# Mixture-of-experts kernel: smaller weight transfers without a gate, rows numbered by partition, expert 1's low parts made in pieces

## What was changed

Six things change. The weights of experts 2 and 3 are loaded by transfers of at most 512 columns (before: 1024, 1792 and 1280 columns), and the wait for slot 1's rows in the queue of loads is gone. Rows in DRAM are numbered so that a partition holds neighbouring rows, so the stores of the conditioned rows and the loads at the end move longer runs; the loads at the end become four, by half, instead of eight. GpSimd sends five batches of rows ahead of the three gathers instead of six. On VectorE the third piece of expert 0 moves ahead of slot 0's low rows, expert 1's low parts are made in five parts spread over items 0 to 2 with the rest in item 3 (before: 1024 columns ahead of item 0, 1792 in item 0, the rest in item 2), and the destinations are worked out in item 5 instead of item 1. TensorE therefore waits, in slot 1, for the first two parts and then for the other three by a new semaphore, and for the whole of expert 1 only ahead of slot 1's first down product. What else depends on the numbering of the rows (the shares of the last two slots, the list of tokens) follows it, and is left out of the diff below with the declarations.

```diff
...
 TILES = TOKENS // P
 PAIRS = EXPERTS // 2
 TOP = 2
+IN_HALF = TILES // HALVES
...
 HI_PIECES = [PIECES[0], PIECES[1], slice(DOWN_AT, HI_COLS)]
-RAW_LOADS = [16, 16, 48]
+SMALL = 512
 PK_A = 0
 PK_W = PK_A + KC * P
...
 GATHERED = 3
-EARLY_TILES = 3
+EARLY_SENDS = 5
 LATE_SLOTS = (1, GATHERED + 1)
 FIRST_TILES = 4
...
         stage_in = [sem(f"stage_in{k}") for k in range(len(PIECES))]
         raw_low_in = [sem(f"raw_low_in{k}") for k in range(len(PIECES))]
         raw_free = [sem(f"raw_free{k}") for k in range(len(PIECES) - 1)]
+        second_ready = sem("second_ready")
         w_ready = sem("w_ready")
         whi_step = sem("whi_step")
         ring_free = sem("ring_free")
...
         def turned_at(s):
             return 2 if s + 1 in LATE_SLOTS else 1
+        def transfers_of(e, k):
+            cols = PIECES[k]
+            step = SMALL if STAGED < e <= STAGED_LOW else cols.stop - cols.start
+            return [slice(at, min(at + step, cols.stop)) for at in range(cols.start, cols.stop, step)]
+        def landed_count(e, k):
+            there = [f for f in range(e + 1) if landed_of(f) is landed_of(e)]
+            return 16 * sum(len(transfers_of(f, k)) + (2 if k == 2 else 0) for f in there)
         LOW_HALF = slice(0, TAIL)
         def step_of(i):
...
             def raw_weights(e):
                 landed = landed_of(e)
-                for k, cols in enumerate(PIECES):
+                for k in range(len(PIECES)):
                     if turn_of(e) and k < 2:
                         sp.wait_ge(raw_free[k], turn_of(e))
                     elif turn_of(e):
                         sp.wait_ge(w_ready, in_raw_before(e) + 1)
-                    if e == STAGED + 1 and k == 1:
-                        sp.wait_ge(rows_in[1], 16)
-                    sp.dma_start(from_raw(e)[:, cols], w_dram[e, :, cols]).then_inc(landed[k], 16)
+                    for part in transfers_of(e, k):
+                        sp.dma_start(from_raw(e)[:, part], w_dram[e, :, part]).then_inc(landed[k], 16)
                 for half in range(2):
                     sp.dma_start(raw_tail(e, slice(half * TAIL, (half + 1) * TAIL)),
                                  wtail_dram[e // 2, (e % 2) * TAIL:(e % 2 + 1) * TAIL, :]).then_inc(landed[2], 16)
...
             sp.wait_ge(w_ready, EXPERTS)
             sp.dma_start(x_back, x_dram[:, :, :]).then_inc(x_back_in, 16)
             sp.wait_ge(scattered, 16 * SENT)
-            back = y_dram[0:TOP * TOKENS, :].rearrange("(k t p) d -> k p t d", k=TOP, p=P)
-            for b in range(TILES // 2):
+            back = y_dram[0:TOP * TOKENS, :].rearrange("(k h p t) d -> k h p t d", k=TOP, h=HALVES, p=P)
+            for h in range(HALVES):
                 for k in range(TOP):
-                    sp.dma_start(y_back[:, k, 2 * b:2 * b + 2, :],
-                                 back[k, :, 2 * b:2 * b + 2, :]).then_inc(y_in[b], 16)
+                    sp.dma_start(y_back[:, k, h * IN_HALF:(h + 1) * IN_HALF, :], back[k, h]).then_inc(y_in[h], 16)
             for b in range(KC * HALVES):
                 sp.wait_ge(out_ready, b + 1)
                 h, c = b // KC, b % KC
...
                            allow_small_or_imprecise_dtypes=True)
             nc.gpsimd.iota(row_no[:, :], [[1, P]], base=1, channel_multiplier=0,
                            allow_small_or_imprecise_dtypes=True)
-            nc.gpsimd.iota(token_id[:, :], [[TOKENS, TOP], [P, TILES]], base=1, channel_multiplier=1,
+            nc.gpsimd.iota(token_id[:, :], [[TOKENS, TOP], [HALF, HALVES], [1, IN_HALF]], base=1,
+                           channel_multiplier=IN_HALF,
                            allow_small_or_imprecise_dtypes=True)
             nc.gpsimd.iota(spare_row[:, :], [[P, SLOTS + 1]], base=TOP * TOKENS + 1, channel_multiplier=1,
                            allow_small_or_imprecise_dtypes=True)
...
                 stack = stack_part(e, LOW_HALF)
                 return nc.gpsimd.tensor_tensor(stack, raw_tail(e, LOW_HALF), as_f32(stack), ALU.subtract)
-            def send(t):
+            def send(n):
+                t, k = n // TOP, n % TOP
+                j = k * TILES + t
                 pool.wait_ge(c_out, t // 2 + 1)
-                for k in range(TOP):
-                    j = k * TILES + t
-                    nc.gpsimd.indirect_dma_start(
-                        out=xs_dram[:, :], out_offset=bass.IndirectOffsetOnAxis(ap=pos_i[:, j:j + 1], axis=0),
-                        in_=c_rows[:, t, :], in_offset=None).then_inc(c_sent[t // FIRST_TILES], 16)
+                nc.gpsimd.indirect_dma_start(
+                    out=xs_dram[:, :], out_offset=bass.IndirectOffsetOnAxis(ap=pos_i[:, j:j + 1], axis=0),
+                    in_=c_rows[:, t, :], in_offset=None).then_inc(c_sent[t // FIRST_TILES], 16)
             pool.wait_ge(pos_ready, 1)
             pool.wait_ge(slots_zeroed, 16)
-            for t in range(EARLY_TILES):
-                send(t)
+            for n in range(EARLY_SENDS):
+                send(n)
             pool.wait_ge(src_ready, 1)
             pool.wait_ge(c_stored, 16 * (TILES // 2))
             for s in range(1, GATHERED + 1):
                 gather(s)
-            for t in range(EARLY_TILES, TILES):
-                send(t)
+            for n in range(EARLY_SENDS, CHOICES):
+                send(n)
             def scatter(s):
                 pool.wait_ge(dst_ready, 1)
...
                 pool.wait_ge(ring_free, e - RING + 1)
                 def high(k):
-                    pool.wait_ge(raw_in[k], RAW_LOADS[k] * (turn_of(e) + 1))
+                    pool.wait_ge(raw_in[k], landed_count(e, k))
                     nc.gpsimd.tensor_copy(hi_part(e, HI_PIECES[k]), raw[:, HI_PIECES[k]]).then_inc(whi_step, 1)
...
                 beside_piece(e, 2)
-            nc.gpsimd.iota(tokens, [[1, TOKENS]], base=0, channel_multiplier=0,
+            nc.gpsimd.iota(tokens, [[HALF, HALVES], [1, IN_HALF], [IN_HALF, P]], base=0, channel_multiplier=0,
                            allow_small_or_imprecise_dtypes=True).then_inc(pool_step, 1)
             for s in range(SCATTERED[EXPERTS - 1][1], SENT):
...
                 return nc.scalar.activation(out, in_, ACT.Copy)
             def expert_hi(e, k):
-                act.wait_ge(landed_of(e)[k], RAW_LOADS[k] * (turn_of(e) + 1))
+                act.wait_ge(landed_of(e)[k], landed_count(e, k))
                 if k == 2 and e == STAGED_LOW:
                     copy(hi_part(e, PIECES[k]), from_raw(e)[:, PIECES[k]])
                     copy(stack_part(e, slice(0, P)), raw_tail(e)).then_inc(whi_ready, 1)
...
                 act.wait_ge(c_done, b + 1)
                 copy(c_rows[:, 2 * b:2 * b + 2, :].rearrange("p t d -> p (t d)"), gu[b][:, :]).then_inc(c_out, 1)
                 act.wait_ge(c_out, b + 1)
-                act.dma_start(c_dram.rearrange("(t p) d -> p t d", p=P)[:, 2 * b:2 * b + 2, :],
+                h, at = 2 * b // IN_HALF, 2 * b % IN_HALF
+                act.dma_start(c_dram.rearrange("(h p t) d -> p h t d", h=HALVES, p=P)[:, h, at:at + 2, :],
                               c_rows[:, 2 * b:2 * b + 2, :]).then_inc(c_stored, 16)
             act.wait_ge(pack_a_in, 16)
...
                 copy(h_hi[i % HBUFS][:, :], ht[i % 2][:, 0:2 * P]).then_inc(h_hi_ready, 1)
             def scale_first(b):
-                act.wait_ge(y_in[b], 32)
+                act.wait_ge(y_in[2 * b // IN_HALF], 16 * TOP)
                 for t in (2 * b, 2 * b + 1):
                     nc.scalar.activation(y_back[:, 0, t, :], y_back[:, 0, t, :], ACT.Copy,
                                          scale=weight[:, t:t + 1]).then_inc(y1_scaled, 1)
...
                 dve.wait_ge(whi_ready, len(PIECES) * e + k + 1)
                 return nc.vector.tensor_tensor(lo_part(e, cols), from_raw(e)[:, cols], as_f32(hi_part(e, cols)),
                                                ALU.subtract)
+            parts = [slice(0, 512), slice(512, 1024), slice(1024, 1536), slice(1536, 2048), slice(2048, DOWN_AT)]
+            def second_lo(n):
+                dve.wait_ge(whi_ready, len(PIECES) * STAGED + (1 if n < 2 else 2))
+                return nc.vector.tensor_tensor(lo_part(STAGED, parts[n]), stage[:, parts[n]],
+                                               as_f32(hi_part(STAGED, parts[n])), ALU.subtract)
             def expert_tail_lo(e):
                 stack = stack_part(e, LOW_HALF)
...
                                             ALU.mult).then_inc(weight_ready, 1)
             expert_lo(0, 1).then_inc(raw_free[1], 1)
+            expert_lo(0, 2)
             slot_lo(0)
             tokens_of_rows()
-            expert_lo(0, 2)
             expert_tail_lo(0).then_inc(w_ready, 1)
-            expert_lo(1, 0)
+            second_lo(0)
             for i in range(ITEMS + 2):
                 s, j = step_of(i)
                 if i < ITEMS:
                     hidden(i)
                 if i == 0:
-                    expert_lo(1, 1)
```

(31 more changed lines are left out.)

## The computation

```python
# x: 1024 tokens x 256 features; 8 adapters of rank 16; 8 experts, hidden 704, top 2
c = x @ W.T + low_rank(x, A, B, scalings, adapter_of_batch)      # "conditioned" rows
weights = softmax_integer(c @ w_gate.T)                          # router, fixed point
top_w, top_i = top_k(weights, 2);  top_w /= top_w.sum(-1)
for e in range(8):
    h = silu(c @ w1[e].T) * (c @ w3[e].T)
    out += combine[:, e] * (h @ w2[e].T)
return x + out
```

## The kernel as it stood

| | |
|---|---|
| time, median of three runs | 205.46 us (205.19 to 205.69) |
| time of the profiled execution | 205.73 us |
| its span in the trace | 203.7 us |
| mean granted TensorE clock | 0.981 |
| TensorE matmul busy | 194.3 us (95% of the span) |
| VectorE, ScalarE, GpSimd busy | 106.1, 82.7, 134.4 us |
| share of the chain that ended last | PE 85%, ACT 5%, DVE 4%, DMA 3% |

### Its profile

One profiled execution on the slowest core, in us unless ns is written; L12 is line 12 of the kernel. 1 busy time (PEld: TensorE's weight loads), 2 busy tenths in 40 slices (PEclk: granted clock), 3 DMA queues, 4 the chain that ended last, 5 costly groups with the idle time before them and its releaser, 6 DMA issues.

```text
span 203.7 us, 3877 instructions
## 1 busy us (share of the span) xinstructions
PE 194.3 (95%) x1209; PEld 171.8 (84%) x1209; DVE 106.1 (52%) x307; ACT 82.7 (41%) x224; POOL 134.4 (66%) x115
## 2 busy tenths in 40 slices
PE   7699999599999999999999999999999999999992
PEld 6387997489988998899888988898889889889881
DVE  0478897954443453345344434443675354435574
ACT  2457484339853333234323432343234323333560
POOL 8300078777899968999998999999143654015700
PEclk9889999889999999999999999999999999999999
DMA  5999994399869992456437417300511121000845
GB/s 134 399 363 343 311 394 176 87 339 389 325 208 320 348 356 112 129 162 201 130 67 252 123 55 237 123 3 26 206 55 51 55 81 51 26 29 26 263 152 208
DMA packets 23346, 37.25 MB, mean 183 GB/s; under 512 B 2080, under 2 KB 17696, under 8 KB 23200
## 3 DMA queue, kind: packets, MB, share of 16 engines
q1 hardware_dynamic: 19680, 30.15, 45.0%
q0 software_dynamic: 1984, 5.25, 7.0%
q10 hardware_dynamic: 1664, 1.61, 2.4%
HBM read 25.45 MB, written 11.54 MB: 182 GB/s over the span
## 4 chain that ended last, share of the span: by engine, by line
PE 85%; ACT 5%; DVE 4%; DMA 3%; ACTq 1%; issue 0%; DVEq 0%; SPq 0%
PE gu L1185 28%; PE gu L1194 14%; PE ya L1222 8%; PE ht L1201 7%; PE ya L1223 7%; PE ya L1224 7%; DMA x<-x_t 3%; ACT w_all L580 3%; PE xt L1165 2%; DVE w_all L875 2%; PE gu L1239 2%; PE gu L1067 2%; PE ya L1217 1%; PE ya L1216 1%; ACT c_rows L580 1%; PE gu L1252 1%
## 5 line engine op out<-in xcount | busy, mean ns | idle before, releaser
L1185 PE MATMUL gu<-w_all,xs_hi 128*128 (+2 forms) x276 | 71.1, 379 | 0.1
L892 DVE TENSOR_TENSOR hid<-gu,sg 128x256 f32<-128x256 f32 x46 | 19.5, 424 | 66.1 <-ACT sg L637 65.0
L1185 PEld LDWEIGHTS gu<-w_all,xs_hi 128*128 128x128 f32 x276 | 47.1, 190 | 4.4 <-issue 0.2
L637 ACT ACTIVATE sg<-gu 128x256 f32<-128x256 f32 x46 | 17.7, 384 | 73.7 <-PE gu L1194 73.7
L476 POOL TENSOR_TENSOR w_all<-raw,w_all 128x1024 fp32r<-128x1024 f32 (+2 forms) x15 | 46.9, 3134 | 0.1
L1194 PE MATMUL gu<-w_all,xs_lo 128*128 (+1 forms) x138 | 40.5, 375 | 0.0
L506 POOL DMA_INDIRECT expert_rows<-rows,dst_i x21 | 20.7, 986 | 28.5 <-DVE hid L892 11.4
L1222 PE MATMUL ya<-w_all,h_hi 128*128 (+1 forms) x115 | 38.7, 337 | 0.4 <-DVE h_lo L907 0.4
L487 POOL DMA_INDIRECT slot_rows<-c_rows,pos_i x16 | 18.4, 1150 | 23.4 <-DVE pos_i L818 18.9
L1223 PE MATMUL ya<-w_all,h_hi 128*128 (+1 forms) x115 | 32.8, 286 | 0.0
L1224 PE MATMUL ya<-w_all,h_lo 128*128 (+1 forms) x115 | 32.5, 283 | 0.0
(11 more groups left out here) (193 smaller groups left out, 269.0 us busy)
## 6 DMA issues: line engine op xcount, KB each, us to landing
raw<-expert_weights SPq DMA_DIRECT2D x6, 896.0 KB
raw<-expert_weights SPq DMA_DIRECT2D x6, 640.0 KB, 5.5
raw<-expert_weights SPq DMA_DIRECT2D x6, 512.0 KB, 6.0
slot_rows<-zeros SPq DMA_DIRECT2D x1, 2432.0 KB, 16.3
expert_rows<-zeros SPq DMA_DIRECT2D x1, 2048.0 KB, 14.6
rows<-expert_rows SPq DMA_DIRECT2D x8, 256.0 KB, 4.3
rows<-slot_rows SPq DMA_DIRECT2D x1, 1152.0 KB, 9.2
cond_rows<-c_rows ACTq DMA_DIRECT2D x4, 256.0 KB
```

Of the source, the lines that this page charges most:

```text
L892: nc.vector.tensor_tensor(hid[i % HBUFS][:, :].rearrange("p (a b) -> p a b", b=P), bank[:, :].rearrange("p (a k b) -> p a k b", k=2, b=P)[ ...
L1185: nc.tensor.matmul(out, stay_hi[:, kc * P:(kc + 1) * P], moving(at, part + first + kc * P, n), start=kc == 0 and part == HI_COLS, stop=False)
```

## Measured

Slower: a run takes 0.77% more time than it did.

The changed kernel took 208.0 us (median of 17 executions, 205.96 to 209.88) against 206.02 us for the kernel before: ratio 1.0077, 95% interval 1.0045 to 1.0109. It is slower, where a gain of 0.9% was forecast. The ratios leave out executions more than 1.5% above the fastest of their kernel, so 1.0077 is less than the quotient of the two medians. Two later comparisons of the same two kernels gave 0.9988 (0.9954 to 1.0022) and 1.0011 (0.9969 to 1.0053). So the size of the loss varies from one comparison to the next, between nothing and 0.8%, but the forecast gain is in none of them.

The account below looks back on a forecast made before the run. TensorE sets the end, held up from 34 to 42 us by VectorE and slot 1's rows. 1.5 us from rows and down product plus up to 0.9 from the clock, less 0.5: 203.5 us against 205.46, within 202.3 to 205.8.

Parts of the forecast that it names:

- The step that failed: Slot 1's gather beside the released loads: about 4 us, rows near 38.0 us, first down product near 38.8, 1.5 us gained.
- The gather's start: Slot 1's gather on GpSimd: issued at 34.0 us instead of 35.95, with the rows' numbers about half a microsecond later.
- the send taken from ahead of it: GpSimd's sixth send, which with its gap took 2.32 us (33.63 to 35.95), goes behind the gathers.
- The clock was taken as a gain only: TensorE's half-speed stretch, 1.74 us busy: if the clock stays up, up to 0.9 us comes back.
- The rival: Released loads hold slot 1's gather for 6.8 us, rows at 40.8 us, time about 206.8 us; chance for slower 0.16.
- The deduction for ScalarE's later wait: At 56.39 us ScalarE waited for the last sends; an earlier TensorE may wait there for SiLU: 0.5 us off.
- The end was not free: At the kernel's end: gains about nothing, as TensorE does not wait for the loads there.

## Looking back

### Why the prediction was wrong

**The main cause.** The forecast was 203.5 us, 1.9 us less than 205.46; measured were 208.0 against 206.02 us, a ratio of 1.0077 (1.0045 to 1.0109). The released loads of experts 2 and 3 hold the gather of slot 1's rows. It took 4.8 us from issue to the turn of the rows in the profiled execution, 5.9 and 5.4 us in two more traces of the changed kernel, against 2.9 us before and 3.4 to 3.5 us in four traces with the wait put back. TensorE then sat idle 2.6 to 4.2 us instead of 0.7 (0 to 1.8 with the wait put back), and in two of the three traces its clock fell behind that gap to about half, from 2.4 to 1.2 GHz. At the second item of slot 1 TensorE was 1.4 us ahead of the kernel before, 0.2 us behind and 2.0 us behind in these three traces, and 2.1 to 2.2 us ahead in all four with the wait. So part or all of what VectorE's new order gave was lost there.

The proof is the pair of kernels that differ by this wait alone, with ScalarE's split of expert 3 two items later and eight loads at the end in both: 0.9950 (0.9916 to 0.9984) of the kernel before with the wait, 1.0061 (1.0030 to 1.0092) without. In the kernel before, taking the wait out, and nothing else, cost 1.2% (ratio 1.0122, 1.0051 to 1.0194, 4 executions). In the changed kernel as it stands the wait alone, put back, made no difference clear of the noise (0.9959 against 0.9988, and 1.0012 against 1.0011), as far as the traces show because a second loss, told below, hides it.

**The step that failed: the gather was put at about 4 us.** The prediction took the range of GpSimd's sends, 2.4 to 6.8 us, and let the shorter transfers pull the gather to the lower middle. So it had the rows near 38.0 us and the first down product 1.5 us earlier than before. The rows were turned at 39.0 to 40.5 us, and that product started 0.8 and 0.7 us earlier in two traces of the changed kernel and 1.0 us later in the third. The sends were the right rows, but their median, 5.3 us, was the better guess, as those sends also ran partly beside loads: with 512-column transfers the gather took 4.8 to 5.9 us, and with the long ones, in one trace of the kernel before without its wait, 6.0 us. By this the shorter transfers helped by a microsecond at most. The Trainium skill's page "DMA: Bandwidth & Descriptors", section "Queues, rings and completion order", says that each DMA engine goes round between the queues it has work for and drains a whole packet before it switches; the traces agree so far as the gather was slower in every run in which loads shared its engines (DMA share 0.84 to 1.07 from 34 to 38 us, against 0.09 to 0.41 with the wait), and no run tests the order of the packets.

**The gather's start was nearly right, for another reason than given.** It was put at 34.0 us and came at 33.8 to 34.6 us in the traces of the changed kernel. But the send taken from ahead of it saved less than its 2.32 us: the fourth send took 3.70 us instead of 2.30, beside two subtractions of VectorE that now run back to back (3.41 us), and in some traces the last store of the conditioned rows landed later than the sends ended. In the profiled execution the first send began 1.2 us earlier (24.42 against 25.59 us), which the prediction did not count on. That the start came out right is in part luck.

**The clock was taken as a gain only.** The prediction said that up to 0.9 us would come back if the clock stayed up. It did in the profiled execution. In another one, in which the rows were turned at the same time (39.1 us), the clock fell to 0.61 and 0.54 in the next two stretches, and the step to the second item of slot 1 took 5.41 instead of 3.88 us, a loss of 1.5 us. A mean granted clock of 0.976 or less came in 20 of 67 executions of the kernels without the wait and in 4 of 111 of those with it, the kernel before among them.

**The rival was named; its mechanism happened, its size did not.** The prediction's strongest way to the other side was that the loads hold the gather for 6.8 us, with a time of 206.8 us and a chance for slower of 0.16. The gather took 4.8 to 5.9 us. That the time still came near (1.0077 of 205.46 us is 207.0 us) is partly luck, as two later comparisons showed no loss; that a shorter hold was enough because of the clock is argued from the traces and not shown by a run of its own.

**The deduction for ScalarE's later wait named the right place and was too small.** Half a microsecond was taken off for ScalarE's wait for the last sends. In the changed kernel this hardly shows (0.16 us), as TensorE comes late. With the wait for the gather put back, TensorE was 2.1 to 2.2 us ahead at slot 1, and 0.8 us ahead in one trace and 0.2 us in another some 17 us later; the kernel came to 0.9959 (0.9918 to 1.0000) and, in a second comparison, 1.0012 (0.9986 to 1.0038). In the first trace 1.1 us went at once behind ScalarE's wait of 1.30 us for the sends. In the second, 1.4 us had gone before that wait could act, while ScalarE waited 1.40 and 0.93 us for weights of experts 2 and 3, whose loads the wait holds back; the prediction did not have these waits, and no run takes them away one by one. With ScalarE's split of expert 3 moved two items later as well, the kernel came to 0.9882 (0.9847 to 0.9918, 6 executions). There the first down product started 1.6 us earlier than before (38.66 against 40.26 us), the clock stayed at 1.00 behind it, and ScalarE waited neither for the sends nor for expert 3's weights: the gain that VectorE's new order can give shows only with both.

**The end was not free.** The prediction had it gain nothing, as TensorE would not wait for the loads there; in the profiled execution 0.7 us of TensorE's lead of 1.4 us was lost there, in a chain of the last scatter (2.4 us) and loads, the last of which landed 7.0 us after its issue. An early TensorE is not the condition: the chain that ended last went through this scatter and these loads also in three traces in which TensorE was 1.6 to 2.0 us late. The eight loads of before in place of the four brought no gain: with the wait and the later split in both, the ratio was 0.9950 with eight and 0.9882 with four, and the first half of the rows landed 6.6 us after the start of the loads instead of 4.7. But the second half came later with four, and in the trace with eight 1.1 us of lead had been lost well ahead of the end, so the two ratios do not price the loads; what share of the loss the end has was not measured by a run of its own.

**What else stays open.** Between the changed kernel and the kernel before, three comparisons gave 1.0077, 0.9988 and 1.0011. The low clock goes with this: a mean of 0.976 or less came in 9 of 19, 1 of 10 and 4 of 12 executions of the changed kernel. Why it came so much oftener in the first was not settled. That the lower clock, apart from the late rows, costs the time was read from two traces; the run meant to show it, with matmuls of zeros in the gap, came to 1.0042 (1.0000 to 1.0084) and decided nothing, as its clock had fallen after an earlier gap.

### What to carry to other kernels

A wait that looks like idle DMA time may be holding bulk loads off a small transfer that is on the critical path; before it is taken out, the small transfer is to be priced beside the loads, by the slow rows of its kind. A lead that TensorE gains early must be followed to the end: here ScalarE, which works in order, waited 5 to 15 us later for weights and for the sends, 1.4 of 2.2 us of lead went in one trace and 1.9 of 2.1 in another, and in the trace with part of that work moved by two items the lead held. And a gap on TensorE costs more than its length when the clock falls behind it, in some executions and not in others, so one trace does not show the price.

### What the runs showed of the hardware

A gap of 2.6 us left the clock at 1.00 in one execution; a gap of 2.95 us at the same place of the same kernel was followed by 0.61 and 0.54 for four microseconds in another. And one indirect send took GpSimd 3.70 us instead of 0.96 us while VectorE ran two subtractions back to back. The send ended 0.8 us after them (32.28 against 31.45 us), and so did two sends beside single subtractions in the kernel before (2.30 and 2.00 us long), so a long subtraction sets when the next send or gather can start. The Trainium skill's "GPSIMD Engine Reference", section "Specifications", says that GpSimd shares its interface to SBUF with VectorE, with contention when a VectorE instruction has two SBUF inputs; these subtractions have two, and the traces agree.
